# Second mixture: residual rows gathered per block, a writing scatter, the second bias beside the first weights, loads reordered

### Which function is being tuned?

```python
y = inter @ w2 + b2 + h                 # end of the second attention block
h = h + (layer_norm(y) * ln_g + ln_b)   # row 1 of the residual

x = layer_norm(h)                       # mixture, D = 192, F = 768, E = 8
probs = softmax(x @ Wg)
gate, expert = max(probs), argmax(probs)
u = silu(x @ W1[expert] + b1[expert])
out = h + gate * (u @ W2[expert] + b2[expert])
```

### What does the change do?

It moves the load of the second weights behind the first batch, and ScalarE's wait for the middle weights to its first Gelu. Gamma and beta of the last two batches are applied by VectorE. The square root of the third normalisation comes ahead of the exponential in the last rounds. One weight load instead of three goes ahead of the first block's rows, and four instead of three are held. The second bias, repeated over 128 partitions, lies beside the first weights, and VectorE adds it. For each block GpSimd gathers the residual rows from `out`, VectorE adds them, and the scatter only writes; empty slots write to one of eight spare areas.

```diff
-EW1 = FF + FF // 2 + FC
-EW2 = FC * D + D
-WDEEP, XDEEP = 3, 6
+EB2 = FF + FF // 2 + FC
+EW1 = EB2 + D
+EW2 = FC * D
+WDEEP, XDEEP = 4, 6
+GAMMAS = 2
+SPARE = 8
+OUT_ROWS = N + SPARE * SLOTB
...
@@ SyncE
+                    sp.wait_ge(s_on, 1)
+                    sp.dma_start(out[N:OUT_ROWS, :].rearrange("(k p) d -> p k d", p=128), bc(v.zero[:, :], SPARE, 1))\
+                        .then_inc(s_ba, 16)
+                    sp.wait_ge(s_hh, 1)
                     for e in range(E1):
                         sp.dma_start(we[:, e * EW2:(e + 1) * EW2], m.d["e1_w2"][e * 128:(e + 1) * 128, :])\
                             .then_inc(s_we, 16)
-                    sp.wait_ge(s_on, 1)
-                    sp.dma_start(out[N:N + 128, :], v.zero[:, :]).then_inc(s_ba, 16)
...
                         if u >= WDEEP:
-                            sp.wait_ge(s_bs, 2 * (u - WDEEP + 1))
+                            sp.wait_ge(s_by, u - WDEEP + 1)
...
-                    for u in range(WDEEP):
+                    load_weights(0)
+                    sp.wait_ge(s_pl, 16 * TILES)
+                    load_rows(0)
+                    load_rows(1)
+                    for u in range(1, NSB):
                         load_weights(u)
-                    sp.wait_ge(s_pl, 16 * TILES)
-                    for u in range(XDEEP):
-                        load_rows(u)
-                    for u in range(WDEEP, NSB):
-                        load_weights(u)
-                        if u + XDEEP - WDEEP < NSB:
-                            load_rows(u + XDEEP - WDEEP)
+                        if u == 1:
+                            load_rows(2)
+                        if u + 2 < NSB:
+                            load_rows(u + 2)
@@ GpSimd
-                        if 0 <= k < B:
+                        if 0 <= k < GAMMAS:
                             pool.wait_ge(s_n2, k + 1)
                             pool.tensor_tensor(v.n2[:, :, :], v.n2[:, :, :], bc(v.gb[:, 0, :], ST, 1), ALU.mult)\
                                 .then_inc(s_gm, 1)
...
+                    def gather(u):
+                        pool.wait_ge(s_to, u + 1)
+                        if u >= 4:
+                            pool.wait_ge(s_by, u - 3)
+                        pool.indirect_dma_start(v.bh1[:, u % 4, :], None, out,
+                                                bass.IndirectOffsetOnAxis(ap=v.to[:, u % XDEEP:u % XDEEP + 1], axis=0))\
+                            .then_inc(s_bg[u % 4], 16)
+
+                    gather(0)
+                    gather(1)
                     for u in range(NSB):
+                        if u + 2 < NSB:
+                            gather(u + 2)
                         pool.wait_ge(s_by, u + 1)
-                        if u:
-                            pool.wait_ge(s_bst[(u - 1) % 4], 16 * ((u - 1) // 4 + 1))
                         pool.indirect_dma_start(out, bass.IndirectOffsetOnAxis(ap=v.to[:, u % XDEEP:u % XDEEP + 1], axis=0),
-                                                v.by[:, u % 4, :], None, compute_op=ALU.add).then_inc(s_bst[u % 4], 16)
+                                                v.by[:, u % 4, :], None).then_inc(s_bst[u % 4], 16)
@@ TensorE, second matmuls of a block
-                        nc.tensor.matmul(ps[:, BD + u % 2, 0:D], m.ones[0:1, 0:SLOTB], we[0:1, bass.ds(wat + FC * D, D)],
-                                         start=True, stop=False)
@@ ScalarE
+                        if f == 0 and j == 0:
+                            act.wait_ge(s_cm, 80)
...
-                    act.wait_ge(s_cm, 80)
...
+                        if 0 <= k < B and not chain:
+                            std(s_var3, k + 1, 2, 1e-5, s_std3)
                         if end:
                             act.wait_ge(s_sh, q + 1)
                             nc.scalar.activation(v.ex[:, :, :], v.sh[:, :, :], ACT.Exp).then_inc(s_ex, 1)
-                        if 0 <= k < B:
+                        if 0 <= k < B and chain:
@@ VectorE
+                        if GAMMAS <= k < B:
+                            mine = v.ht[:, ST * k:ST * (k + 1), :]
+                            dve.wait_ge(s_n2, k + 1)
+                            link(nc.vector.tensor_tensor(v.n2[:, :, :], v.n2[:, :, :], bc(v.gb[:, 0, :], ST, 1), ALU.mult))
+                            dve.wait_ge(s_hb, k + 1)
+                            nc.vector.tensor_tensor(mine, mine, v.n2[:, :, :], ALU.add).then_inc(s_hn, 1)
...
                         if u >= 4:
                             dve.wait_ge(s_bst[u % 4], 16 * (u // 4))
-                        nc.vector.tensor_scalar(v.by[:, u % 4, :], ps[:, 5 + u % 2, 0:D], v.bx[:, u % XDEEP, XD:XD + 1], None,
-                                                ALU.mult).then_inc(s_by, 1)
+                        link(nc.vector.tensor_tensor(v.by[:, u % 4, :], ps[:, 5 + u % 2, 0:D],
+                                                     v.bw[:, u % WDEEP, EB2:EW1], ALU.add))
+                        dve.wait_ge(s_bg[u % 4], 16 * (u // 4 + 1))
+                        nc.vector.scalar_tensor_tensor(v.by[:, u % 4, :], v.by[:, u % 4, :], v.bx[:, u % XDEEP, XD:XD + 1],
+                                                       v.bh1[:, u % 4, :], ALU.mult, ALU.add).then_inc(s_by, 1)
```

More of the change, by code:

```diff
@@ L1773, in __init__ @@
         self.by = sb("l1_by", [128, 4, D])
+        self.bh1 = sb("l1_bh", [128, 4, D])
         self.odd = sb("l1_odd", [128, 2])
@@ L1797, in second_layer @@
                      "logit", "shift", "ex", "onehot", "rank", "slots", "placed", "count", "where", "link",
-                     "brow0", "brow1", "brow2", "brow3", "brow4", "brow5", "bw0", "bw1", "bw2", "bturn", "bx",
-                     "bup", "bsilu", "bdown", "bout", "twice", "base", "badd0", "badd1", "badd2", "badd3",
-                     soft=("placed", "badd0", "badd1", "badd2", "badd3")) as (
+                     "brow0", "brow1", "brow2", "brow3", "brow4", "brow5", "bw0", "bw1", "bw2", "bw3", "bturn", "bx",
+                     "bup", "bsilu", "bdown", "bout", "twice", "base", "bput0", "bput1", "bput2", "bput3",
+                     "token", "own0", "own1", "own2", "own3",
+                     soft=("placed", "bput0", "bput1", "bput2", "bput3", "own0", "own1", "own2", "own3")) as (
                 s_cw, s_cm, s_we, s_on, s_h, s_ya, s_hc, s_var1, s_std1, s_n1, s_x, s_xf, s_mc, s_mu, s_mx, s_e,
@@ L1804, in second_layer @@
                 s_l, s_sh, s_ex, s_oh, s_r, s_sl, s_pl, s_cnt, s_at, s_lk,
-                s_b0, s_b1, s_b2, s_b3, s_b4, s_b5, s_bw0, s_bw1, s_bw2, s_bt, s_bx,
-                s_bu, s_bs, s_bd, s_by, s_tw, s_ba, s_bst0, s_bst1, s_bst2, s_bst3):
+                s_b0, s_b1, s_b2, s_b3, s_b4, s_b5, s_bw0, s_bw1, s_bw2, s_bw3, s_bt, s_bx,
+                s_bu, s_bs, s_bd, s_by, s_tw, s_ba, s_bst0, s_bst1, s_bst2, s_bst3,
+                s_to, s_bg0, s_bg1, s_bg2, s_bg3):
             s_bst = (s_bst0, s_bst1, s_bst2, s_bst3)
-            s_br, s_bw = (s_b0, s_b1, s_b2, s_b3, s_b4, s_b5), (s_bw0, s_bw1, s_bw2)
+            s_bg = (s_bg0, s_bg1, s_bg2, s_bg3)
+            s_br, s_bw = (s_b0, s_b1, s_b2, s_b3, s_b4, s_b5), (s_bw0, s_bw1, s_bw2, s_bw3)
             with nc.Block() as block:
@@ L2120, in block_down @@
                             last = nc.tensor.matmul(ps[:, BD + u % 2, 0:D], v.bh[:, u % 2, f, :],
-                                                    we[:, bass.ds(wat + f * D, D)], start=False, stop=f == FC - 1)
+                                                    we[:, bass.ds(wat + f * D, D)], start=f == 0, stop=f == FC - 1)
                         last.then_inc(s_bd, 1)
@@ L2410, in columns @@
                         link(nc.vector.tensor_scalar(v.odd[:, u % 2:u % 2 + 1], tok, 0.0, None, ALU.is_equal))
-                        link(nc.vector.tensor_tensor(v.odd[:, u % 2:u % 2 + 1], v.odd[:, u % 2:u % 2 + 1], m.k("row"), ALU.mult))
-                        link(nc.vector.scalar_tensor_tensor(v.to[:, u % XDEEP:u % XDEEP + 1], tok, float(N),
-                                                            v.odd[:, u % 2:u % 2 + 1], ALU.add, ALU.add))
+                        link(nc.vector.scalar_tensor_tensor(v.odd[:, u % 2:u % 2 + 1], m.k("row"), float(u % SPARE * SLOTB),
+                                                            v.odd[:, u % 2:u % 2 + 1], ALU.add, ALU.mult))
+                        nc.vector.scalar_tensor_tensor(v.to[:, u % XDEEP:u % XDEEP + 1], tok, float(N),
+                                                       v.odd[:, u % 2:u % 2 + 1], ALU.add, ALU.add).then_inc(s_to, 1)
+                        dve.wait_ge(s_to, u + 1)
                     def rows_done(u):
@@ L2583, in layout @@
     tails = w1[:, 128:].reshape(E1, 64, 2, FF // 2).transpose(0, 2, 1, 3).reshape(E1, 128, FF // 2)
[L2584 to L2588, removed]
+    b2 = np.repeat(i["L1_ffn_b2"].reshape(E1, 1, D), 128, 1)
+    a["e1_w1"] = np.concatenate([w1[:, :128], tails, b1, b2], 2).reshape(E1 * 128, EW1)
```

(3 more changed lines are left out.)

### What does the profiler show before the change?

How to read it: one execution, slowest core, us unless ns; L and a number is a source line. 1 busy time by engine, 2 the same in 40 slices (tenths; PEclk the granted TensorE clock), 3 DMA queues, 4 the chain that set the end, 5 groups by cost and what they waited for, 6 DMA issues and landing times. The chain is left out here.

```text
span 1068.2 us, 13434 instructions
## 1 busy us (share of the span) xinstructions
PE 867.5 (81%) x5086; PEld 614.9 (58%) x5086; DVE 414.0 (39%) x1014; ACT 312.7 (29%) x617; POOL 239.3 (22%) x208
## 2 busy tenths in 40 slices
PE   4679998878969999998897499999337879629995
PEld 2567777654543344433543388888325667428884
DVE  4834555221133445550399222323112453531220
ACT  2344445320201354442242011111023333413331
POOL 4477000000000000000023326462401201531222
PEclk9869999956555899996689599999758999859998
DMA  4993000000100000000126637561470000144661
GB/s 130 264 255 75 4 1 1 1 16 0 35 0 1 1 1 1 1 2 0 46 70 239 238 107 254 191 228 17 92 273 1 1 10 10 43 127 118 159 168 20
DMA packets 47861, 85.46 MB, mean 80 GB/s; under 512 B 8454, under 2 KB 37310, under 8 KB 45749
## 3 DMA queue, kind: packets, MB, share of 16 engines
q1 hardware_dynamic: 35092, 74.04, 22.1%
q0 software_dynamic: 11248, 9.53, 5.4%
q10 hardware_dynamic: 1456, 1.02, 0.4%
HBM read 62.16 MB, written 22.38 MB: 79 GB/s over the span
## 5 line engine op out<-in xcount | busy, mean ns | idle before, releaser
L1241 DVE TENSOR_REDUCE a_neg<-ps 111x2 f32<-111x666 f32 x72 | 61.4, 853 | 86.1 <-PE ps L1144 86.1
L1182 ACT ACTIVATE a_p<-ps 111x666 int32<-111x666 f32 x72 | 52.3, 727 | 83.3 <-PE ps L1156 83.3
L1144 PE MATMUL ps<-a_k,a_q 32*111 32x333 f32 x288 | 67.1, 545 | 10.4 <-DVE a_neg L1241 10.3
L1156 PE MATMUL ps<-a_q,a_k 32*111 32x333 f32 x288 | 64.1, 523 | 2.3 <-ACT a_p L1182 2.0
L1609 ACT ACTIVATE ex_silu<-ps 128x501 f32<-128x501 f32 x32 | 18.9, 590 | 150.7 <-PE ps L1564 150.7
L1556 PE MATMUL ps<-ex_xa,ex_w 128*128 128x167 f32 x384 | 61.0, 317 | 2.1 <-DVE ex_hidden L1628 1.5
L1556 PEld LDWEIGHTS ps<-ex_xa,ex_w 128*128 128x128 f32 x384 | 58.1, 198 | 4.5 <-DVE ex_xb L1621 2.4
L1075 PE MATMUL ps<-cen,a_wqk 96*128 96x333 f32 x96 | 48.4, 598 | 8.0 <-DVE cen L1218 8.0
L2215 ACT ACTIVATE h<-ps,l_bw 128x128 f32<-128x128 f32 x108 | 29.9, 376 | 81.0 <-PE ps L2105 81.0
L1410 POOL MEMSET y_rows<- 111x2304 f32 x1 | 2.0, 2018 | 219.9 <-POOLq L133 219.9
L1628 DVE TENSOR_TENSOR ex_hidden<-ex_silu,ps 128x501 f32<-128x501 f32 x32 | 21.6, 677 | 71.1 <-ACT ex_silu L1609 69.8
(11 more groups left out here) (324 smaller groups left out, 1791.3 us busy)
## 6 DMA issues: line engine op xcount, KB each, us to landing
ex_w<-in_e_gu SPq DMA_DIRECT2D x16, 1152.0 KB, 11.2
slot_x<-txt_zeros SPq DMA_DIRECT2D x5, 2470.0 KB, 29.8
l_bw<-in_e_w SPq DMA_DIRECT2D x18, 579.0 KB, 3.9
ex_w<-in_e_d SPq DMA_DIRECT2D x16, 576.0 KB, 8.3
l_we<-in_e_w SPq DMA_DIRECT2D x8, 672.0 KB, 12.3
l_bx<-slot_x SPq DMA_DIRECT2D x18, 130.0 KB, 2.1
txt_w<-in_txt_w SPq DMA_DIRECT2D x4, 576.0 KB
y_rows<-y_rows SPq DMA_DIRECT2D x2, 999.0 KB
```

Of the source, the lines that this page charges most:

```text
L1144: last = nc.tensor.matmul(ps[0:RT, FRONT + i, 0:SEQ], q[r, n % 4, t * RT:(t + 1) * RT], k[r, n % 4, :], start=True, stop=True)
L1156: last = nc.tensor.matmul(ps[0:RT, WEIGH + i, 0:SEQ], k[r, n % 4, t * RT:(t + 1) * RT], q[r, n % 4, :], start=True, stop=True)
L1182: nc.scalar.activation(p[:, n % 2, t, 2 * pair:2 * pair + 2, :], ps[0:RT, WEIGH:WEIGH + 2, 0:SEQ], ACT.Relu, bias=127.0 * MANT, scale=LOG2 ...
L1241: nc.vector.tensor_reduce(neg[:, n % 2, t, 2 * pair:2 * pair + 2, DH], ps[0:RT, FRONT:FRONT + 2, 0:SEQ], AX.X, ALU.max, negate=True).then_ ...
```

### How fast was the old version?

| what | before |
|---|---|
| time, median of 3 runs | 1062.28 us (1061.27 to 1063.43) |
| the profiled execution's own time | 1070.05 us |
| its span | 1068.2 us |
| TensorE busy | 867.5 us, 81% of the span |
| VectorE busy | 414.0 us, 39% |
| ScalarE busy | 312.7 us, 29% |
| GpSimd busy | 239.3 us, 22% |
| second layer begins | about 775.8 us into the span |
| first transposes of the blocks | 958.6 us |
| start of the last accumulating scatter | 1060.3 us |
| chain that ended last, share of `out<-l_by,l_to` | 7% |

### Did it help?

Change in run time: -2.8%.

The changed kernel took 1036.42 us at the median of 4 runs (1032.71 to 1036.91), the kernel before 1062.86 us at the median of 4 (1061.27 to 1073.76). The ratio of the two is 0.9722, with a 95% interval from 0.9654 to 0.9791: faster. A second comparison later gave 1038.60 against 1065.71 us, ratio 0.9737 (0.9634 to 0.984), an interval that reaches to a gain of 1.6%. The medians are over all executions, the ratios over the fast ones alone, which leaves out those over 1.5% above the fastest of their kernel.

The account below looks back on a forecast made before the run. The prediction saw four places in the second layer on the path that sets the end, with TensorE pacing the blocks. Its terms, 8.6 + 3 + 2 + 9 + 3.5 - 1 = 25 us, gave 1037 us, range 1030 to 1046.

Parts of the forecast that it names:

- The start: Second layer's start: ScalarE's square root waits for a load queued with all second weights; moving the wait saves 8.6 us.
- Gamma and beta: End of the rounds: VectorE applies them instead of late GpSimd; about 3 us for the last batch, almost nothing before.
- The entry to the blocks: First rows land in 4.5 us behind three weight loads; with one load ahead, about 2 us saved.
- The blocks: TensorE repeats every 5.24 us without a gap; dropping the bias matmul saves 0.52 us times 18, 9 us.
- The scatter's chain: Blocks: the accumulating scatter only trails TensorE, so dropping its own wait gives nothing per block.
- The tail: Last scatter starts 4.0 us after its rows; a plain write starts at once, less about 0.5 us: 3.5 us.
- The costs: Whole change: extra semaphores and a fuller DMA cost perhaps 1 us.
- The fear that gathers and writes would wait for each other: Blocks: both serialise on GpSimd's queue, 10 us a block instead of 5.2, about 1125 us; chance of slower 0.03.

### Why was the prediction right, and on which terms it was not?

The prediction said 1037 us, a gain of 25 us, and the kernel took 1036.4 us. The main cause is the shorter second layer: 260.2 us instead of 292.4 us in the traces, and 260.1 us in a second trace of the changed kernel. Its largest part is the bias matmul that left TensorE's loop. A turn of the loop fell from 5.24 to 4.53 us, and the stretch from the first block's result to the last one's from 86.04 to 74.13 us. With the matmul alone put back into the changed kernel, the stretch took 86.06 us.

Point by point:

- **The start, predicted 8.6 us, measured 10.0 us.** The step said that ScalarE's first square root waited for a load that it didn't need, and that its table load of 1.28 us was already done. With the wait moved, the table load also comes sooner, while the input is still being made. So the gain was 8.65 us and 1.3 us. With this part alone in the kernel before, the first transposes came 10.0 us sooner and the layer became 10.5 us shorter.
- **Gamma and beta, predicted 3 us, all in the last batch; measured 3.2 us.** VectorE no longer waits behind GpSimd's scatters. The last batch gave 2.3 us: its statistics begin 2.64 us behind the normalisation's start instead of 5.06 us. The batch before, taken as nothing because TensorE sets the pace there, gave 0.9 us; its statistics came 3.6 us sooner, but most of that was waited elsewhere. The same 3.2 us came back with all of it on GpSimd again. The rounds as a whole became 3.5 us shorter.
- **The entry to the blocks, predicted 2 us, measured 2.3 us to the first transposes.** With the old order of the loads alone put back it took 2.9 us more. Over all traces, this step took 8.3 to 9.1 us in the new order and 10.7 to 11.4 us in the old one.
- **From there to the first result, not in the sum, measured 1.7 us.** 0.7 us are the bias matmul in the first block's turn. The other 0.9 us are not the change's as far as the traces show. TensorE begins the blocks after an idle time, at the lower of its two clock levels, and the granted clock over the first 8 us was 0.79 in the trace of the changed kernel and 0.65 in that of the kernel before. The same instructions took from 7.08 us at 0.79 to 8.60 us at 0.58 in the eight traces, and the 8.60 us came from a kernel that differs from the changed one only in the bias.
- **The blocks, predicted 9 us, measured 11.9 us.** The mechanism was right, and the term that was mis-sized is the price of the bias matmul. It was taken as 0.52 us, from its start to the next matmul's. The turn fell by 0.71 us, 17 times between the first and the last block, since the matmuls behind it and the step ahead of it each became 0.1 us shorter as well. The Trainium skill, "TensorE: Matmul & The Clock Gate", section "Why this matters for your kernels", says that a matmul over 32 rows takes as long as one over 128. This trace agrees as far as it goes: one row was no cheaper than a full matmul. The twelve matmul instructions of the second weights take 1.95 us, 0.16 us each, and the two of the bias cost 0.71 us, 0.35 us each. Why one row costs more here isn't shown.
- **The scatter's chain.** The prediction read the accumulating scatters, 7% of the span in the chain that ended last, as trailing TensorE, and held that their wait cost nothing per block. That TensorE wasn't held up by them was right: with the bias matmul put back and the scatters only writing, the turn was 5.24 us again. But the rows read couldn't show it. In the kernel before every scatter but the first waited for the one before, in steps of 5.25 us, as long as TensorE's turn. With the accumulating scatter put back into the changed kernel, TensorE's turn stayed at 4.53 us and the scatters followed one another every 4.63 us, so they can go faster than 5.25 us; what made them land later before isn't shown. Beside the new turn they fell behind: the last scatter began 6.17 us after VectorE took up the last rows, in the kernel before 4.38 us and in the changed one 1.09 us. So bias and scatter belong together, though the second is worth much less.
- **The tail, predicted 3.5 us, measured 3.3 us.** From VectorE's work on the last rows to the last scatter it took 1.09 us instead of 4.38 us.
- **The costs, predicted 1 us, measured 0.4 us**, from the last scatter to the end of the span. GpSimd had more room than thought: a gather took 0.97 us and a plain scatter 0.99 us, where 1.55 us had been taken from the accumulating one. The fear that gathers and writes would wait for each other came to nothing. GpSimd waited for VectorE, never for a transfer.

The stages measured add up to 32.2 us, of which about 1 us is the clock's at the blocks' entry; the terms predicted add up to 25 us, and yet the time was met within 1 us. That is partly luck. The timed medians differ by 26.4 us, and in the second comparison by 27.1 us. With 292.4 and 260.2 us for the second layer, and about 1.8 us between a run's time and its span, the medians leave 769 us of first layer for the kernel before and 774 us for the changed one. The first layer's instructions are untouched, and its end lay between 761.5 and 782.8 us in eight traces. Whether these 5 us are chance, or whether the change has a hand in them, was not settled. Against a hand of the change speaks that the kernel with nothing but the bias matmul put back leaves 761 to 772 us by the same sum, in four executions. The interval of the ratio allows a gain from 22 to 37 us and holds both numbers.

### What carries over to other kernels?

- Price a matmul that you take out of a full TensorE loop by the whole turn, not by the gap to its neighbour's start, and don't count on a one-row matmul being cheap; VectorE, which waited over 1 us in every turn, took 0.36 us for the same addition.
- A chain that names a DMA may only be trailing. Compare its own step (landing plus issue) with the turn of the engine that feeds it. If they are close, as 5.25 and 5.24 us were here, the trace can't tell which sets the pace, and a faster loop may need both changes.
- When a part of a program varies more between executions than the change is worth, compare the part that you changed, from its own start, in two traces, and stretch by stretch: a stretch in which the clock rises took 7.1 to 8.6 us here with the same instructions.

### What did the runs show of the hardware?

The first layer is the same in all eight kernels, yet it ended at 761.5 us in one and at 782.8 us in another. The stretch from 300 to 400 us, its attention, in the windows view of these two; the columns are the window, its length, busy us and instruction counts of TensorE, weight loads, VectorE, ScalarE and GpSimd, then the granted clock, the DMA share and GB/s. First the kernel with the bias as a matmul:

```profile
300.00:400.00 100.00, 84.99 (x537) 38.10 (x538) 46.41 (x68) 34.23 (x59) 1.66 (x4) 0.86 0.00 1
```

Then the one with the accumulating scatter:

```profile
300.00:400.00 100.00, 86.37 (x417) 36.99 (x418) 37.76 (x54) 26.83 (x46) 1.98 (x4) 0.65 0.00 0
```

TensorE is busy 85 and 86% of both, but the granted clock is 0.86 in one and 0.65 in the other, and it got through 537 matmul instructions in one and 417 in the other. Up to 300 us they were level, with 1170 and 1167. In the other six traces the clock of this stretch was 0.84 where the layer ended at 765.8 us, and 0.67 to 0.73 where it ended between 772.3 and 777.8 us. The share stands between the clock's two levels of 1.2 and 2.4 GHz, and how much of the attention fell to the lower one differed from run to run. The Trainium skill, "TensorE: Matmul & The Clock Gate", section "Part 1: The HAM clock gate (the "warmup" mystery)", says that the cold start is variable between runs but costs under 1% of a typical span. That figure is for the start alone. Here 21 us of about 1040 us, 2%, lie between the ends of the first layer in two traces, and the two parted in a stretch where TensorE had long been at work.
